# Graph attention visits: the leaky relu split in two, scores in four partition strips, and score rows masked by VectorE out of PSUM

## What was changed

The leaky relu is written as 0.2 x + 0.8 relu(x). The linear half for the sources is computed once for each node (four numbers appended to its row, so a gathered row has 260 elements) and added by eight small matmuls in each visit; the destination's half, which is the same for all edges of a destination, drops out of the softmax. ScalarE alone makes relu(x). Scores lie in four strips of partitions (0, 32, 64, 96), each 256 edges wide. The spread rows are taken from PSUM by VectorE, which adds the mask in the same instruction; ScalarE's copies of them, the mask's matmuls and VectorE's pass over the copied rows go.

```diff
-            def act_scaled(v, b):
+            def act_relu(v, b):
                 act.wait_ge(msg_ps[b], v + 1)
-                act.activation(lrelu_t[:, b, :], banks(2 * b, 2), ACT.Copy, scale=0.2).then_inc(scaled_ready[b], 1)
+                act.activation(relu_t[:, b, :], banks(2 * b, 2), ACT.Relu).then_inc(relu_ready[b], 1)
+                if b == 1:
+                    act.sem_inc(idx_free, 1)
...
             def act_scores(v):
                 act.wait_ge(e_ps, v + 1)
-                act.activation(e_row_b[0:EH, :], ps[0:EH, 4, 0:P], ACT.Copy)
-                act.activation(e_row[0:EH, :], ps[0:EH, 4, 0:P], ACT.Copy).then_inc(e_copied, 1)
-                act.wait_ge(fold_done, v + 1)
-                for k in range(2 * HEADS):
-                    act.wait_ge(bc_ps, 8 * v + k + 1)
-                    act.activation(score_r[:, k // HEADS, (k % HEADS) * HT * P:(k % HEADS + 1) * HT * P], banks(ROW_BANK[k % 3]), ACT.Copy)\
-                        .then_inc(bc_copied, 1)
+                act.activation(e_row_b, ps[:, 4, 0:WJ], ACT.Copy)
+                act.activation(e_row, ps[:, 4, 0:WJ], ACT.Copy).then_inc(e_copied, 1)
...
+            def dve_linear_scores(g):
+                t2 = bass.ds(2 * g, 2)
+                dve.tensor_tensor(self_m, xl[:, t2, 0:HID], att_lin.rearrange("p (o n) -> p o n", o=1).broadcast_to((P, 2, HID)), ALU.mult)
+                dve.drain()
+                dve.tensor_reduce(xl[:, t2, HID:XW], self_m.rearrange("p t (h d) -> p t h d", h=HEADS), AX.X, ALU.add)
                 dve.drain()
...
-            def dve_mask_rows(v):
-                dve.wait_ge(bc_copied, 8 * v + HEADS)
-                rows = score_r[:, 0, :].rearrange("p (h n) -> p h n", h=HEADS)
-                dve.tensor_tensor(rows, rows, mask[:, 0:HT * P].rearrange("p (h n) -> p h n", h=1)
-                                  .broadcast_to((P, HEADS, HT * P)), ALU.add)
...
+            def dve_rows(v, first, end):
+                for k in range(first, end):
+                    b, h = k // HEADS, k % HEADS
+                    if k == 0:
+                        dve.drain()
+                    dve.wait_ge(bc_ps, 8 * v + k + 1)
+                    dve.tensor_tensor(score_r[:, b, h * HT * P:(h + 1) * HT * P], banks(ROW_BANK[k % 3]),
+                                      mask[:, b * HT * P:(b + 1) * HT * P], ALU.add).then_inc(bc_copied, 1)
...
             def dve_both(at, before, after):
                 if before.w is None:
                     before.load_window(dve)
-                dve_mask_rows(before.v)
                 dve_maxima(before)
-                dve_lrelu(at.v, 0)
                 dve_exponents(before.v)
-                dve_lrelu(at.v, 1)
                 dve_weigh(before.par, before.v, 0)
                 dve_weigh(before.par, before.v, 1)
                 dve_mask(at.par, at.v)
                 dve_edge_hots(at.par)
+                dve_rows(at.v, 0, 3)
                 if after is not None:
                     dve_one_hots(after)
                 if at.w is None:
                     at.load_window(dve)
                 dve_sums(before)
+                dve_rows(at.v, 3, 2 * HEADS)
...
+            def pe_linear(par, v):
+                if not isinstance(v, int):
+                    pe.wait_ge(bc_copied, 8 * v)
+                for f in range(TJ):
+                    for j in range(NJ):
+                        pe.matmul(ps[JP * j:JP * j + HEADS, 4, f * P:(f + 1) * P], gath[par][:, TJ * j + f, HID:XW], ident[:],
+                                  start=(f == 0), stop=False, skip_group_check=True)
+
             def pe_scores(v):
                 for b in range(2):
-                    if b == 0 and not isinstance(v, int):
-                        pe.wait_ge(bc_copied, 8 * v)
-                    pe.wait_ge(lrelu_ready[b], v + 1)
-                    for t in range(HT):
-                        for k in range(KH):
-                            a = (k * HT + t) * P
-                            last = pe.matmul(ps[0:EH, 4, 0:P], att_w[:, k, b * HT + t, :], lrelu_t[:, b, a:a + P],
-                                             start=(b == 0 and t == 0 and k == 0), stop=(b == 1 and t == HT - 1 and k == KH - 1))
+                    pe.wait_ge(relu_ready[b], v + 1)
+
+                for k in range(KH):
+                    for j in range(NJ):
+                        b, a = j // 2, k * HT * P + (j % 2) * WJ
+                        last = pe.matmul(ps[JP * j:JP * j + HEADS, 4, 0:WJ], att_b[:, k, :], relu_t[:, b, a:a + WJ],
+                                         start=False, stop=(k == KH - 1), skip_group_check=True)
                 last.then_inc(e_ps, 1)
...
                     o = banks(ROW_BANK[k % 3])
-                    if b == 1:
-                        if k == HEADS:
-                            pe.wait_ge(mask_ready, v + 1)
-                        pe.matmul(o, ident_b[:], rows_of(mask, b), start=True, stop=False, skip_group_check=True)
-                    for t in range(HT):
-                        j = (b * HT + t) * HEADS + h
-                        last = pe.matmul(o[:, t * P:(t + 1) * P], ident_b[0:EH, j:j + 1].broadcast_to((EH, P)), e_row_b[0:EH, :],
-                                         start=(b == 0 and t == 0), stop=(t == HT - 1), skip_group_check=True)
+                    for i in range(2):
+                        row = JP * (2 * b + i) + h
+                        last = pe.matmul(o[:, i * WJ:(i + 1) * WJ], ident_b[:, row:row + 1].broadcast_to((P, P)), e_row_b,
+                                         start=(i == 0), stop=(i == 1), skip_group_check=True)
                     last.then_inc(bc_ps, 1)
...
                 pe_destinations(par, at)
                 pe_sources(par, at, 0)
                 pe_sources(par, at, 1)
+                pe_linear(par, at.v)
                 pe_exponents(1 - par, before.v)
                 pe_scores(at.v)
                 pe_sums(1 - par, before.v, 0)
```

More of the change, by code:

```diff
@@ L45, in gnn_then_peer_ffn @@
     SLOT = HD + 1
+    XW = HID + HEADS
     SUMS = HEADS * SLOT
+    TJ = 2
+    NJ = T // TJ
+    WJ = TJ * P
+    JP = P // NJ
     EH = T * HEADS
@@ L109, in gnn_then_peer_ffn @@
         att_b = carve(KH * HEADS).rearrange("p (k h) -> p k h", k=KH)
-        att_w = carve(KH * T * EH).rearrange("p (k t j) -> p k t j", k=KH, t=T)
         dcol = carve(NTL)
@@ L116, in gnn_then_peer_ffn @@
         g_at = at[0]
-        xl = carve(NT * HID).rearrange("p (t n) -> p t n", t=NT)
+        xl = carve(NT * XW).rearrange("p (t n) -> p t n", t=NT)
         xr = carve(NT * HID).rearrange("p (t n) -> p t n", t=NT)
@@ L125, in gnn_then_peer_ffn @@
         att_s = carve(HID)
+        att_lin = carve(HID)
         dst_i = carve(NTL, I32)
@@ L145, in gnn_then_peer_ffn @@
         at[0] = g_at
-        gath = [carve(T * HID).rearrange("p (t n) -> p t n", t=T) for _ in range(2)]
+        gath = [carve(T * XW).rearrange("p (t n) -> p t n", t=T) for _ in range(2)]
         wgt = carve(T * HEADS * SLOT).rearrange("p (t n) -> p t n", t=T)
-        lrelu_t = carve(T * HID).rearrange("p (b n) -> p b n", b=2)
+        relu_t = carve(T * HID).rearrange("p (b n) -> p b n", b=2)
         oh_e = [carve(T * P).rearrange("p (t n) -> p t n", t=T) for _ in range(2)]
@@ L154, in gnn_then_peer_ffn @@
         idx = [carve(T, I32) for _ in range(2)]
-        e_row = carve(P)
-        e_row_b = carve(P, BF16)
+        e_row = carve(WJ)
+        e_row_b = carve(WJ, BF16)
         score_r = carve(2 * HEADS * HT * P, BF16).rearrange("p (b n) -> p b n", b=2)
@@ L233, in gnn_then_peer_ffn @@
         ROW_BANK = (4, 6, 5)
-        xl_dram = nc.dram_tensor("xl_rows", (NT * P, HID), F32, kind="Internal").ap()
+        xl_dram = nc.dram_tensor("xl_rows", (NT * P, XW), F32, kind="Internal").ap()
         comp_dram = nc.dram_tensor("comp_rows", (NT, P, COMP), F32, kind="Internal").ap()
@@ L256, in gnn_then_peer_ffn @@
         attb_in = sem("attb_in")
-        attw_ready = sem("attw_ready")
+        attb_ready = sem("attb_ready")
         xl_out = sem("xl_out")
@@ L273, in gnn_then_peer_ffn @@
         ohd_ready = sem("ohd_ready")
-        mask_ready = sem("mask_ready")
         mw_ready = sem("mw_ready")
         msg_ps = [sem("msg_ps_a"), sem("msg_ps_b")]
-        scaled_ready = [sem("scaled_ready_a"), sem("scaled_ready_b")]
-        lrelu_ready = [sem("lrelu_ready_a"), sem("lrelu_ready_b")]
+        relu_ready = [sem("relu_ready_a"), sem("relu_ready_b")]
         e_ps = sem("e_ps")
@@ L282, in gnn_then_peer_ffn @@
         bc_copied = sem("bc_copied")
-        fold_done = sem("fold_done")
         m_ready = sem("m_ready")
@@ L468, in _ @@
             pool.memset(zero_pool[:], 0)
-            pool.memset(att_w, 0.0)
             pool.memset(att_b, 0.0).then_inc(attb_zero, 1)
@@ L576, in act_front @@
             def act_front(at, after):
-                act_scaled(at.v, 0)
-                act_scaled(at.v, 1)
+                act_relu(at.v, 0)
+                act_relu(at.v, 1)
```

(69 more changed lines are left out.)

## What the kernel has to compute

```python
msg = xl[src] + xr[dst]                       # 256 = 4 heads x 64
act = jnp.where(msg > 0, msg, 0.2 * msg)
e = jnp.einsum('ehd,hd->eh', act, att)        # a score for each edge and head
m = jax.ops.segment_max(e, dst)
p = jnp.exp(e - m[dst])
out = segment_sum(p * xl[src], dst) / segment_sum(p, dst)
```

## Where the time went without the edit

| What | Value |
|---|---|
| median of three runs | 1985.31 us |
| span of the profiled execution | 1985.6 us (its own time 1987.4 us) |
| busy: PE, DVE, ACT, POOL | 1804.7, 1354.3, 445.4, 457.0 us |
| one visit in the timeline, GpSimd's pace instruction (L496) at 513.16 us to the next one at 532.99 us | 19.83 us |
| busy from 250 to 500 us: PE, DVE, ACT, POOL | 229.94, 174.25, 91.33, 128.02 us |

### Profiler output for the unedited kernel

One profiled execution on the slowest core, in us unless ns is written; L12 is line 12 of the kernel. 1 busy time (PEld: TensorE's weight loads), 2 busy tenths in 40 slices (PEclk: granted clock), 3 DMA queues, 4 the chain that ended last, 5 costly groups with the idle time before them and its releaser, 6 DMA issues. The chain is left out here.

```text
span 1985.6 us, 29542 instructions
## 1 busy us (share of the span) xinstructions
PE 1804.7 (91%) x9780; PEld 1302.9 (66%) x9825; DVE 1354.3 (68%) x3781; ACT 445.4 (22%) x760; POOL 457.0 (23%) x467
## 2 busy tenths in 40 slices
PE   3959999999999999999877999999899999999997
PEld 2737676767676767676744877777666676667664
DVE  6646666666666667676645486677786776677674
ACT  0113333333333333333312111111101000000000
POOL 0034545454545454545400000000000000000000
PEclk9979999999999999999978999999899999999999
DMA  4032323232323232323240100012212212111121
GB/s 168 0 101 65 92 67 92 67 92 68 91 68 91 68 92 67 91 67 92 54 169 0 55 12 24 24 64 99 102 48 90 90 36 78 48 48 36 36 94 57
DMA packets 51843, 139.30 MB, mean 70 GB/s; under 512 B 14493, under 2 KB 18077, under 8 KB 51809
## 3 DMA queue, kind: packets, MB, share of 16 engines
q0 software_dynamic: 21120, 62.94, 11.1%
q1 hardware_dynamic: 30688, 75.93, 10.9%
HBM read 126.50 MB, written 12.33 MB: 70 GB/s over the span
## 5 line engine op out<-in xcount | busy, mean ns | idle before, releaser
L500 POOL DMA_INDIRECT arena<-xl_rows,arena x352 | 428.3, 1217 | 93.4 <-issue 87.2
L565 ACT ACTIVATE arena<-ps 128x512 bf16<-128x512 f32 x352 | 200.4, 598 | 139.2 <-PE ps L1294 130.6
L1264 PE MATMUL ps<-ident,arena 128*128 128x128 f32 x1408 | 175.9, 278 | 61.0 <-DMA arena<-xl_rows,arena 61.0
L1264 PEld LDWEIGHTS ps<-ident,arena 128*128 128x128 f32 x1408 | 167.3, 192 | 76.1 <-DMA arena<-xl_rows,arena 69.8
L1441 PE MATMUL ps<-slot,arena 128*128 128x512 f32 x480 | 210.3, 596 | 5.6 <-DVE arena L1165 3.2
L1423 PE MATMUL ps<-arena,slot 128*128 (+1 forms) x960 | 211.4, 381 | 2.9 <-ACT arena L656 2.9
L1423 PEld LDWEIGHTS ps<-arena,slot 128*128 128x128 f32 x960 | 182.4, 191 | 28.3 <-issue 3.7
L1309 PE MATMUL ps<-arena 128*128 128x260 f32 x704 | 180.7, 399 | 1.8 <-DVE arena L921 1.8
L1145 DVE SCALAR_TENSOR_TENSOR arena<-arena 128x128 f32<-128x128 f32 x640 | 171.5, 345 | 13.3 <-DMA arena<-comp_rows 9.4
L1441 PEld LDWEIGHTS ps<-slot,arena 128*128 128x128 f32 x480 | 91.7, 191 | 115.5 <-issue 111.5
L1276 PE MATMUL ps<-arena 128*32 128x128 f32 x1408 | 165.3, 273 | 0.6 <-DVE arena L928 0.5
(11 more groups left out here) (232 smaller groups left out, 2062.9 us busy)
## 6 DMA issues: line engine op xcount, KB each, us to landing
arena<-comp_rows SPq DMA_DIRECT2D x40, 576.5 KB, 3.7
arena<-in_dst SPq DMA_DIRECT2D x44, 512.0 KB, 4.3
slot<-in_down_t POOLq DMA_DIRECT2D x3, 2048.0 KB, 9.7
slot<-in_up POOLq DMA_DIRECT2D x3, 2048.0 KB, 8.2
comp_rows<-arena SPq DMA_DIRECT2D x10, 576.5 KB, 3.1
arena<-xl_rows,arena POOLq DMA_INDIRECT x352, 3.3
xs<-in_x SPq DMA_DIRECT2D x4, 1024.0 KB, 10.3
out<-xs SPq DMA_DIRECT2D x4, 1024.0 KB
```

What stands on the lines that cost most here:

```text
L500: pool.indirect_dma_start(gath[par][:, t, :], None, xl_dram[:, :], bass.IndirectOffsetOnAxis(ap=idx[par][:, t:t + 1], axis=0)).then_inc(g_ ...
L565: act.activation(score_r[:, k // HEADS, (k % HEADS) * HT * P:(k % HEADS + 1) * HT * P], banks(ROW_BANK[k % 3]), ACT.Copy)\
L1264: last = pe.matmul(ps[:, 2 * b + k, t * P:(t + 1) * P], gath[par][:, b * HT + t, k * P:(k + 1) * P], ident[:], start=False, stop=(t == HT ...
```

## Measured

Change in run time: +3.3%.

The changed kernel takes 2050.95 us (median of four runs, 2050.21 to 2054.1) against 1985.18 us before (median of four, 1983.2 to 1985.42): a ratio of 1.0326, 95% interval 1.0307 to 1.0345. It is slower by 66 us; the forecast was 15 us slower.

The account below looks back on a forecast made before the run. The prediction took a loop through VectorE's score rows and TensorE to bound each visit at 20.1 us. Over 43 visits, 0.27 us more each is 12 us, plus 2 us of setup: 2000 us, range 1966 to 2046.

Parts of the forecast that it names:

- its longer loop: Each visit, exponents' eviction through sums, VectorE's rows, TensorE's rows, destinations and sources to exponents: 19.4 us plus the linear matmuls.
- strips running one after another: Linear matmuls ahead of the exponents: without the four strips side by side they take 1.9 us, a visit 21.3 us.
- an eviction: VectorE taking one score row from PSUM: estimated 0.6 to 0.7 us, half of the 1222 ns one; eight per visit.
- the linear matmuls: Eight f32 matmuls of 128 columns ahead of the exponents: 1.9 us one after another, about 0.5 with strips together.
- The prediction's second loop: Gathers, second sources, exponents, weighing, which frees the buffer for the next gathers: 18.9 us a visit plus the linear matmuls.
- its fastest case: Strips fully together and rows evicted at 0.55 us, so the gathers' loop alone sets 19.4 us a visit: about 1967 us.
- the 14.2 us of gathering: Part of a visit before the change outside the 5.63 us from second sources to freed buffer, taken as gathering.
- destinations and first sources 4.6: TensorE's stretch behind its score rows in each visit, priced at 4.6 us from the profile before.
- a wait on TensorE ahead of row 6: TensorE's rows 6 and 7 wait for VectorE's rows 3 and 4, which come behind the sums; no separate size given.
- The setup: Ahead of the visits: two more VectorE instructions of 512 elements before the store, estimated at 2 us.
- ScalarE's relief gains nothing: In the visits: that ScalarE loses its eight copies was said to gain nothing.

## Review

### Why the direction was right and the size was wrong

**Main cause.** The change makes TensorE wait 2.9 to 3.7 us in every visit for VectorE's evictions of score rows, which stand behind the sums in VectorE's order (the eight rows go through three banks, so TensorE's row 6 needs the bank of row 3). From the end of that wait TensorE's clock is granted at 0.50 through the last rows and some or nearly all of the destination matmuls. This is shown by a kernel that differs from the changed one only in twelve matmuls of no use placed in that wait: it takes 1990.07 us in place of 2050.95, its visits 19.83 us in place of 21.32, with the clock at 1.00. That is nearly the whole loss; without the half clock the change comes out at 1.0014 of the time before (interval 1.0000 to 1.0027).

**The direction was right by luck.** The prediction called for a slower kernel because its longer loop came to 20.1 us a visit against 19.83 before. With the clock held that loop measured 19.83 us, no longer than a visit before. So nearly all of the measured slowdown comes from a term that the forecast did not have. The price that the prediction gave for strips running one after another, 21.3 us a visit, meets the measured 21.32 us by coincidence: the strips did run side by side.

**The loop that sets a visit was named rightly.** The prediction said that the gathers would stop being the limit and that a loop through TensorE and VectorE would take over: exponents, weighing, one-hots, sums, VectorE's rows 3 and 4, TensorE's rows 6 and 7, destinations, sources, linear matmuls. It summed this loop to 19.9 us with the strips running together, which the 19.83 us with the clock held bears out. The parts fit too: an eviction was put at 0.6 to 0.7 us and took 0.62, the linear matmuls at about 0.5 us with strips together and took 0.62. Eight score matmuls of 256 columns took 1.05 us, where 16 of 128 columns, the same columns in all, had taken 3.75 us: a factor of 3.6. The Trainium skill, "TensorE: Matmul & The Clock Gate", section "Measured speedup vs the span model", has 2.38 times for three column tiles. The trace agrees that such strips run side by side; no run here has three of them.

**The other loop was put too long.** The prediction's second loop, that of the gathers, came to 19.4 us a visit with strips together, and its fastest case, 1967 us, rested on it. With the evictions placed ahead of the sums and the clock held a visit takes 18.71 us with the same gathers, so this loop cannot need more than that. One gather kept GpSimd busy for 1217 ns on average before the change and for 1072 ns in the changed kernel, where the prediction had carried the 14.2 us of gathering over as they stood; why a gather got shorter was not tried.

**The step that failed.** All durations of TensorE were carried over from the profile before as they stood, as if its clock were fixed: "destinations and first sources 4.6" us. Before the change the clock is at 1.00 in every stretch of the visits, so these rows held only for that level. The prediction itself put a wait on TensorE ahead of row 6, and did not ask what the clock does behind it. At half clock the stretch from row 6 to the first sources takes 5.1 us on average in place of 3.6. This 1.5 us a visit, some 60 us in all, is the missing term; the forecast of 20.1 us a visit and 2000 us had no room for it, and neither had the range up to 2046 us: no term of the sum is a slower clock.

**VectorE's load as such is not the cause.** With the same evictions placed ahead of the sums, and nothing else changed, the kernel took 1975.7 us, 0.9947 of before. With TensorE also kept busy by seven matmuls of no use in its wait, so that the clock held, it took 1942.26 us, 0.9777 of before, at 18.71 us a visit. So the order is worth 1.12 us a visit at full clock (19.83 against 18.71). The prediction had this wait in its loop, since it saw that the rows come behind the sums.

**The split and the strips are not the cause.** With ScalarE's copies put back, and split, strips and linear matmuls kept, the kernel took 1983.52 us; with TensorE also kept busy while it waited for gathered rows, 1957.95 us, 28 us less than the kernel before in the same set of runs. In these two kernels the smaller load of TensorE pays only while its clock holds.

**Small terms.** The setup grew by 3.8 us (first pace instruction of GpSimd at 124.70 us, before at 120.87), against 2 us forecast. The prediction also said that ScalarE's relief gains nothing. ScalarE was busy 116 us in place of 293 between 150 and 950 us, and the visits got longer, but no run tests the relief by itself.

**What stays open.** In the changed kernel visits of 22.5, 21.2, 21.1 and 20.5 us take turns with great regularity. The trace shows that the half clock lasts for different shares of the destinations; why it ends earlier in one visit than in the next was not tried. With the evictions ahead of the sums the wait is 1.80 us in every visit, and the clock falls behind it in three visits of four (19.8 to 20.2 us) and holds in the fourth (18.4 to 18.5 us); so the length of the wait alone does not decide it.

### What to carry to other kernels

Work taken off an engine was no gain here, because a wait opened in its place. For each matmul loop ask where TensorE will stand idle after the change, and price what follows that wait at half clock as well as at full. When one engine evicts for another, put the evictions that free the other's buffers ahead of work that nobody waits for; here five evictions moved ahead of two small sums were worth 48 us of 1990 with the clock held. Matmuls of no use in a wait are a cheap test of whether the clock is a term: here they made the kernel 61 us faster, with the granted clock back at 1.00.

### What the runs showed of the hardware that was not expected

The clock fell behind a wait little longer than ones through which it had held. Before the change TensorE stood 1.38 us before the second sources in every visit, besides several waits of 0.25 us between rows, and its clock was at 1.00 throughout. With VectorE's rows ahead of the sums it stood 1.80 us before row 6, with waits of about 0.2 us on either side, and in the visit shown the clock fell to 0.55 over the destinations, which took 4.22 us for 11 records, where 2.54 us was measured with the clock held. In every fourth visit of the same kernel the clock stayed at 1.00 behind the same 1.80 us. With ScalarE's copies put back a wait of 1.76 us in one visit was followed by sources at full speed (2.05 us), and a wait of 2.73 us in the next by the same sources in 2.79 us, at a granted clock of 0.70.

The clock also comes back at different points. In the changed kernel, behind a wait of 3.67 us, it stood at 0.50 for most of the 11 destination records (4.63 us); behind 3.66 us two visits before it came back in the middle of them (3.30 us), and so it did behind 2.94 us in the visit between (3.24 us). And a kernel whose TensorE did 2.6 us more in each of 43 visits was 61 us faster for it.
